# Second graph product by tokens, a new item order in the first stage, and bisection ends formed by both halves with one PE product a round

**Profiler page.** The page is one execution under the profiler, slowest core; times in us unless marked ns, Lnnn a source line. Parts: engine busy times, 40 slices in busy tenths (PEclk is TensorE's granted clock), DMA queues, the critical chain, the costliest instruction groups (busy, mean ns, idle before and its releaser), DMA issues.

```text
span 1099.5 us, 16047 instructions
## 1 busy us (share of the span) xinstructions
PE 708.0 (64%) x3304; PEld 510.1 (46%) x3304; DVE 761.5 (69%) x3701; ACT 486.3 (44%) x1113; POOL 460.1 (42%) x852
## 2 busy tenths in 40 slices
PE   0468667576866762098888889215786159999931
PEld 0346545464554542065555556203453037777621
DVE  2867687776778665147777777676886766666685
ACT  0345344444534431053334335004987016767675
POOL 4003544646355466346666667500000913333234
PEclk9968596777868665588889889557998559999965
DMA  9700100001010000433232332351000000000023
GB/s 261 183 1 1 44 12 33 27 17 41 4 43 14 31 33 25 144 97 99 84 96 89 88 95 84 107 184 56 0 0 0 1 0 1 0 0 0 0 58 95
DMA packets 45621, 58.99 MB, mean 54 GB/s; under 512 B 11307, under 2 KB 28851, under 8 KB 45558
## 3 DMA queue, kind: packets, MB, share of 16 engines
q1 hardware_dynamic: 35222, 34.42, 11.0%
q0 software_dynamic: 10336, 23.89, 6.7%
HBM read 29.99 MB, written 28.29 MB: 53 GB/s over the span
## 4 chain that ended last, share of the span: by engine, by line
DVE 44%; PE 32%; ACT 7%; issue 7%; DMA 2%; POOL 2%; SPq 2%; DVEq 2%; ACTq 0%; POOLq 0%; PEldq 0%
PE bank L624 30%; DVE rec L1377 5%; DVE piv L1375 4%; DVE work L1414 2%; ACT work L1030 2%; ACT work L1103 2%; PE bank L628 2%; POOL placed L554 1%; DVE hs_ L1293 1%; DVE H L1294 1%; DVE vrow L1287 1%; PE bank L633 1%; DVE offd L1289 1%; DVE X L1423 1%; DVE stA L1564 1%
## 5 line engine op out<-in xcount | busy, mean ns | idle before, releaser
L624 PE MATMUL bank<-work,ring 128*128 128x256 f32 (+1 forms) x732 | 225.5, 457 | 11.8 <-DVE work L1714 5.3
L572 POOL DMA_INDIRECT results<-work,result_rows x156 | 150.5, 964 | 103.9 <-DVE work L1414 60.3
L624 PEld LDWEIGHTS bank<-work,ring 128*128 128x128 f32 x732 | 137.0, 199 | 69.8 <-issue 35.9
L554 POOL DMA_INDIRECT placed<-XT,place_rows x128 | 124.6, 973 | 37.9 <-issue 37.9
L911 ACT ACTIVATE work<-bank 128x512 f32<-128x512 f32 x135 | 79.3, 594 | 117.9 <-PE bank L633 96.5
L628 PE MATMUL bank<-C,work 128*128 128x128 f32 x320 | 65.3, 353 | 66.6 <-ACT work L938 26.2
L624 PE MATMUL bank<-H,red 128*128 128x64 f32 x128 | 33.8, 355 | 100.0 <-DVE H L1294 99.9
L594 POOL COPY work<-XT 128x64 f32 x288 | 55.3, 236 | 99.2 <-PE bank L624 84.5
L580 POOL TENSOR_TENSOR X<-X,wide 128x128 f32 x64 | 26.3, 445 | 146.4 <-DVEq L617 146.4
L1714 DVE TENSOR_TENSOR work<-work,slot_gate 128x512 f32<-128x512 f32 x72 | 49.7, 692 | 52.4 <-ACT work L1066 52.4
L628 PEld LDWEIGHTS bank<-C,work 128*128 128x128 f32 x320 | 49.7, 184 | 74.9 <-issue 26.1
(11 more groups left out here) (371 smaller groups left out, 1580.2 us busy)
## 6 DMA issues: line engine op xcount, KB each, us to landing
XT<-placed SPq DMA_DIRECT2D x39, 288.0 KB
total_T<-results SPq DMA_DIRECT2D x16, 512.0 KB, 4.9
placed<-total_T SPq DMA_DIRECT2D x15, 288.0 KB, 3.2
X<-x SPq DMA_DIRECT2D x8, 512.0 KB, 7.4
out<-work SPq DMA_DIRECT2D x16, 256.0 KB, 2.3
results<-work,result_rows POOLq DMA_INDIRECT x156
placed<-XT,place_rows POOLq DMA_INDIRECT x128, 2.3
total_T<-L_ffn_W POOLq DMA_DIRECT2D x1, 1024.0 KB, 6.9
```

Of the source, the lines that this page charges most:

```text
L554: pool.indirect_dma_start(placed, bass.IndirectOffsetOnAxis(at, 0), rows2[p % ROW_BUFS][:, b, :], None) \
L572: pool.indirect_dma_start(results, bass.IndirectOffsetOnAxis(at, 0), work[6 + g % Y_SLOTS][:, j * P:(j + 1) * P], None) \
L624: return nc.tensor.matmul(o, l, r, start=start, stop=stop)
```

**Old kernel.**

- median of three runs: 1102.08 us (1101.41 to 1113.65)
- profiled execution: 1101.28 us, span 1099.5 us
- busy share of the span: PE 64%, DVE 69%, ACT 44%, POOL 42%
- 200 to 300 us (first stage): PE 69.74 us, DVE 74.19 us, ACT 46.59 us, POOL 49.68 us busy; granted clock 0.76
- 500 to 600 us (second stage): PE 86.15 us, DVE 77.56 us, ACT 39.57 us, POOL 62.15 us busy; granted clock 0.89
- scattering on POOL: 128 indirect DMAs, mean 973 ns, 0.3 us of issue ahead of each
- first preparation: DVE works on the expert bias from about 28 to 35 us; the first pair's layer norm is applied from 38.34 us
- chain that ended last: DVE 44%, PE 32%, ACT 7%, issue 7%

**Computes.**

```python
x = x + L0_gnn(layernorm(x), adj)      # 128 graphs x 64 nodes x 128 features
x = x + L0_ffn(layernorm(x))           # top-2 of 8 experts
x = x + L1_gnn(layernorm(x), adj)      # spectral: eigenvectors of a 64 x 64 Laplacian
x = x + L1_ffn(layernorm(x))           # experts chosen per graph, layer norm at the end

def L0_gnn(x, adj):
    conv = lambda x, wl, wn, b: x @ wl + adj @ (x @ wn) + b
    h = relu(conv(x, w1_loop, w1_neigh, b1))
    h = relu(conv(h, w2_loop, w2_neigh, b2))
    return (x + h) * 0.5

def L0_ffn(x):
    top2 = top_k(softmax(x @ gate_w + gate_b), 2)
    return sum over e of weight[e] * (gelu(x @ W1[e] + b1[e]) @ W2[e] + b2[e])

def L1_gnn(x, A):
    U = eigh(normalized Laplacian of A)[1]
    return U @ (relu((U.T @ x) @ W1 + b1) @ W2 + b2)
```

**Change tried.** The second graph convolution is computed per token: `U` forms h times w2_neigh by tokens, `V` forms the bias and h times w2_loop by tokens, and `W` adds the product of the graph matrix with the evacuated `U`. The weights and the bias are halved ahead of time, and one DVE operation adds the rectified result to `X`. Seven Householder steps stand in each pair and eight after the last pair, with the last pair's routing (`END_A`). The first product of a turn signals by itself (`row`); ACT takes the turned matrix and the column out of PSUM (`take`); the root has the square of the pivot in its scale; signs, norms and pivots are kept by step, and the off-diagonal is formed once at the end. In the bisection both halves hand over counts and values, and two matmuls under one signal bring sums to all partitions; the rows are shared out so that a round ends with a group.

```diff
-STEPS_PER_PAIR = STEPS // PAIRS
+STEPS_PER_PAIR = 7
...
+ORDER_A = steps("""
+T1:0 sums:0 G1:0 sq:0 take:0 stat1:0 pos:0 stat1:1 h1:0 h2:0 fold:0 x1a:0 x1a:1 rA:0 aggr1:0 h1:1 cT1:0
+fcopy:0 cG1:0 take:1 sq:1 h2:1 aggr1:1 prob:0 cmp:0 h1:2 h2:2 inv1:0 h1:3 inv1:1 h2:3 x1b:0 h1:4 h2:4
+stat2:0 aggr2:0 h1:5 inv2:0 h2:5 x1b:1 stat2:1 turn:0 G1:1 M1:0 fold:1 T1:1 turn:1 U:0 V:0 exp:0 relu1:0
+fcopy:1 std1:0 sq:2 take:2 cU:0 cG1:1 fcopy:2 std1:1 cT1:1 take:3 sq:3 apply1:0 fcopy:3 relu1:1 sq:4 take:4
+cpre:0 cU:1 fcopy:4 std2:0 sq:5 take:5 apply2:0 fcopy:5 cT2:0 std2:1 take:6 sq:6 apply2:1 fcopy:6 fold:2
+turn:2 M1:1 W:0 fold:3 turn:3 pre:0 U:1 fold:4 turn:4 V:1 W:1 fold:5 T2:0 turn:5 logit:0 aggr2:1 fold:6 T2:1
+cT2:1 turn:6 h1:6 inv2:1 apply1:1 h2:6 logit:1 send:0""")
+END_A = steps("""
+sq:0 h1:0 sums:0 take:0 fold:0 pos:0 turn:0 fold:1 fcopy:0 turn:1 fold:2 h2:0 rA:0 h1:1 h2:1 h1:2 prob:0
+h2:2 cmp:0 h1:3 h2:3 sq:1 take:1 exp:0 fcopy:1 sq:2 take:2 fcopy:2 sq:3 take:3 fcopy:3 sq:4 take:4 cpre:0
+fcopy:4 sq:5 take:5 fcopy:5 take:6 sq:6 turn:2 fold:3 turn:3 pre:0 h1:4 h2:4 h1:5 h2:5 fold:4 turn:4
+counted:0 fold:5 turn:5 fold:6 turn:6 fcopy:6 sq:7 take:7 table:0 h1:6 h2:6 h1:7 h2:7 fold:7 tri:0 send:0
+turn:7 fcopy:7""")
...
+def walk_out(order, ahead, behind, end, item):
+    for name, i in order:
+        if name in ahead:
+            item(name, i, 0)
+    for it in range(PAIRS):
+        for name, i in order:
+            if name in ahead:
+                if it + 1 < PAIRS:
+                    item(name, i, it + 1)
+            elif name in behind:
+                if it:
+                    item(name, i, it - 1)
+            else:
+                item(name, i, it)
+    for name, i in end:
+        item(name, i, PAIRS - 1 if name in behind else PAIRS)
...
-                elif name == "B1":
-                    pe.wait_ge(s["relu1"], n)
-                    transposes(T[i], work[6 + i]).then_inc(s["B1"], 1)
-                elif name == "G2":
-                    pe.wait_ge(s["ctok"], n)
+                elif name == "U":
+                    pe.wait_ge(s["relu1"], n)
                     for k in range(BLOCKS):
-                        last = mm(G[i][:, k * P:(k + 1) * P], work[8 + i][:, k * P:(k + 1) * P], adjT[:])
-                    last.then_inc(s["G2"], 1)
-                elif name == "M2":
-                    pe.wait_ge(s["cG2"], n)
-                    mm(HB[i][:], gw[:, 2, :], work[6 + i][:], stop=False)
-                    mm(HB[i][:], gw[:, 3, :], work[4 + i][:], start=False).then_inc(s["M2"], 1)
-                elif name == "B2":
-                    pe.wait_ge(s["relu2"], n)
-                    transposes(T[i], work[8 + i]).then_inc(s["B2"], 1)
+                        last = mm(G[i][:, k * P:(k + 1) * P], work[6 + i][:, k * P:(k + 1) * P], gw[:, 3, :])
+                    last.then_inc(s["U"], 1)
+                elif name == "V":
+                    pe.wait_ge(s["relu1"], n)
+                    mm(HB[i][:], onesb[0:3, :], b0b[:, EXPERTS:EXPERTS + 1, :].broadcast_to([3, BLOCKS, D]), stop=False)
+                    for k in range(BLOCKS):
+                        last = mm(HB[i][:, k * P:(k + 1) * P], work[6 + i][:, k * P:(k + 1) * P], gw[:, 2, :],
+                                  start=False, stop=False)
+                    last.then_inc(s["V"], 1)
+                elif name == "W":
+                    pe.wait_ge(s["cU"], n)
+                    mm(HB[i][:], adjT[:], work[8 + i][:], start=False).then_inc(s["W"], 1)
...
+                    pe.wait_ge(s["cU"], 2 * p + (3 if p < PAIRS - 1 else 2))
...
                 elif name == "fold":
                     pe.wait_ge(s["h2"], step + 1)
+                    pe.wait_ge(s["take"], step + 1)
                     mm(E[:, NODES:2 * NODES], red[:, 0:2, :], H[:, 0:NODES]).then_inc(s["fold"], 1)
                 elif name == "turn":
                     pe.wait_ge(s["fcopy"], step + 1)
-                    mm(E[:, 0:NODES], H[:, 0:1].broadcast_to([P, P]), red[:, 1, :])
-                    mm(E[:, 2 * NODES:4 * NODES], H[:], AH_Q).then_inc(s["turn"], 1)
+                    mm(E[:, 0:NODES], H[:, 0:1].broadcast_to([P, P]), red[:, 1, :]).then_inc(s["row"], 1)
+                    mm(turned, H[:], AH_Q).then_inc(s["turn"], 1)
...
-            def lower_ends(it):
-                pe.wait_ge(s["lo_set"], it + 1)
-                mm(bank[7][:, 0:1], const("twice"), lo[:, 0:1]).then_inc(s["lo_ps"], 1)
-
             def meeting(it):
                 pe.wait_ge(s["meet"], it)
-                pe.wait_ge(s["lo_in"], it)
-                mm(bank[7][:, P:P + 2 * SECTIONS], const("upper_half"), meet[:]).then_inc(s["met"], 1)
+                mm(bank[7][:, 0:2 * SECTIONS], const("twice"), meet[:, 0:2, :])
+                mm(bank[7][:, 2 * SECTIONS:4 * SECTIONS], const("upper_twice"), meet[:, 2:4, :]).then_inc(s["met"], 1)
...
                 elif name == "sq":
                     act.wait_ge(s["h1"], step + 1)
-                    nc.scalar.activation(hs_[:, 7:8], hs_[:, 2:3], ACT.Sqrt).then_inc(s["sq"], 1)
+                    nc.scalar.activation(norms_[:, step:step + 1], vrow[:, 1:2], ACT.Sqrt, scale=vrow[:, 1:2],
+                                         bias=hs_[:, 1:2]).then_inc(s["sq"], 1)
+                elif name == "take":
+                    act.wait_ge(s["turn"], step + 1)
+                    nc.scalar.activation(hs_[:, 11:12], turned[:, 0:1], ACT.Copy,
+                                         scale=const("below")[:, step:step + 1]).then_inc(s["vcol"], 1)
+                    copy(red[:, 0:3:2, :], turned.rearrange("p (a n) -> p a n", n=NODES)).then_inc(s["take"], 1)
...
                 elif name == "x1b":
-                    dve.wait_ge(s["B2"], n)
+                    dve.wait_ge(s["W"], n)
                     dve.wait_ge(s["x1a"], n)
-                    V_.scalar_tensor_tensor(xs, tile3(T[i][:]), 0.5, xs, ALU.mult, ALU.add) \
-                        .then_inc(s["x1b"], 1)
+                    V_.scalar_tensor_tensor(xs, tile3(HB[i][:]), 0.0, xs, ALU.max, ALU.add).then_inc(s["x1b"], 1)
...
             def next_round(link, it):
                 dve.wait_ge(s["met"], it)
+                link(V_.tensor_copy(both[:], bank[7][:, 0:4 * SECTIONS].rearrange("p (a k) -> p a k", k=SECTIONS)))
+                low_count, low_piv, up_count, up_rec = (both[:, j, :] for j in range(4))
+                V_.tensor_tensor(cnt[:, 0, :], low_count, up_count, ALU.add)
+                link(V_.scalar_tensor_tensor(cnt[:, 1, :], up_rec, b2_join[:], low_piv, ALU.mult, ALU.add))
...
-                for row in range(ROWS_IN_ALL * g // GROUPS0, ROWS_IN_ALL * (g + 1) // GROUPS0):
+                for row in range(ROW_AT[g], ROW_AT[g + 1]):
```

The pointwise part of the new step on DVE:

```diff
                 elif name == "h1":
-                    dve.wait_ge(s["turn"], step + 1)
+                    dve.wait_ge(s["row"], step + 1)
...
-                    V_.tensor_tensor_reduce(out=scrap[:, 0:NODES - 1], in0=vrow[:, 1:NODES],
-                                            in1=vrow[:, 1:NODES], scale=1.0, scalar=1e-30, op0=ALU.mult,
-                                            op1=ALU.add, accum_out=total).then_inc(s["h1"], 1)
...
-                    take_turned()
...
+                    left = vrow[:, 2:max(width, 2) + 1]
+                    V_.tensor_tensor_reduce(out=scrap[:, 0:left.shape[1]], in0=left, in1=left, scale=1.0,
+                                            scalar=1e-30, op0=ALU.mult, op1=ALU.add, accum_out=sigma) \
+                        .then_inc(s["h1"], 1)
```

More of the change, by code:

```diff
@@ L109, in constants @@
     put("upper_half", p[:, None] == p[None, :] + n)
+    put("upper_twice", (p[:, None] >= n) & (p[:, None] - n == p[None, :] % n))
     put("blocks", p[:, None] // n == p[None, :] // n)
@@ L166, with walk @@
 BEHIND_C = ("stat2", "aggr2", "std2", "inv2", "apply2", "xT", "cxT", "mean")
-def walk(engine, order, ahead, behind, item, begin=lambda where, it: None, rolled=True):
+def walk_out(order, ahead, behind, end, item):
[14 more added lines that the diff above has]
+        item(name, i, PAIRS - 1 if name in behind else PAIRS)
+def walk(engine, order, ahead, behind, item, begin=lambda where, it: None):
     def body(it, with_ahead, with_behind, first):
@@ L189, in walk @@
     body(0, True, False, True)
[L190 to L197, removed]
+    with engine.Fori(1, PAIRS - 1) as it:
+        begin("loop", it)
+        body(it, True, True, False)
     begin("last", 0)
@@ L235, in build @@
         table_scrap = [total_T[:, (2 + i) * TILE:(2 + i) * TILE + TABLE0 * EXPERTS] for i in (0, 1, 2)]
-        bias_scrap = [total_T[0:3, (6 + 2 * i) * TILE - 1024:(6 + 2 * i) * TILE] for i in range(2)]
+        N_BIAS = (EXPERTS + 1) * D
+        bias_scrap = [total_T[0:3, 2 * TILE + i * N_BIAS:2 * TILE + (i + 1) * N_BIAS] for i in range(2)]
         W1 = sb("W1", [P, EXPERTS, 2 * HIDDEN])
@@ L556, in send, with item @@
                             .then_inc(s[f"send{p % ROW_BUFS}"], 16)
[L558 removed]
```

(70 more changed lines are left out.)

284 lines of the change are left out of this document (134 added, 150 removed).

**After the run.** Faster: a run takes 7.1% less time than it did.

The changed kernel takes 1022.24 us (median of five runs, 1021.62 to 1027.81), the kernel before, run beside it, 1105.02 us. The ratio is 0.9287, with an interval from 0.9251 to 0.9323. The profiled execution of the changed kernel took 1027.81 us, the longest of the five, so the two profiled spans are only 73.5 us apart (1099.5 and 1026.0 us).

A forecast was written before the change was run, and what follows sets the result against it. The chain of waits through Householder steps was taken to bound the first stage, DVE the expert stage. 1102 - 97 (pairs) + 14 (end) + 2 (preparation) - 11 (expert stage) = 1010 us; stated 1012 us, range 982 to 1046.

The forecast's parts named there:

- the shorter Householder step: First stage: one step falls from about 5.7 us to about 4.5 us, mainly by DVE starting after the turn's first product.
- the chain of waits through one step: First stage: neither PE nor DVE is full, so waits from one Householder step to the next set the pair's period.
- The smaller work of the second graph product: First stage: two transposing groups, a graph product and one evacuation fewer per tile; no time of its own.
- the missing step: First stage: each pair loses one Householder step; seven steps give 32 us if nothing stands in the way.
- The pair: First stage: a pair falls from 47.75 us to 35.5 us; eight pairs save about 97 us.
- collisions: First stage: in-order collisions add something to the 32 us of seven steps; 35.5 us a pair was taken.
- the strongest way to the other side: Fold and turn queue behind long PE products; a pair stays 50 us, total about 1125 us; slower by over 2%: 0.02.
- The end: After the last pair: eight missing steps stand there and the sends begin later, giving back 14 us.
- The longer preparation: Preparation of the kernel: gives back 2 us.
- The expert stage's gain: Bisection, where DVE is the chain: a round's end falls from 3.97 us to about 2 us; six rounds save 11 us.

**Why the prediction held, and which of its steps missed.**

The forecast was 1012 us, from 982 to 1046; the changed kernel takes 1022 us, against 1105 us of the kernel before.

**The main cause: the shorter Householder step.** The prediction said that the chain of waits through one step sets the pair, because neither PE nor DVE is full. For the kernel before that holds. With the old item order, eight steps in a pair and the new graph product, the kernel takes 1040.9 us; with the old step's late start of DVE and its five extra DVE operations put back in it, 1105.7 us. A pair goes from 40.2 to 47.7 us (46.8 us in the kernel before; ACT keeps its part of the new step in this run). From each start of DVE to the next, the eight steps of one pair go from 4.41, 4.68, 4.79, 4.38, 4.59, 5.27, 5.90 and 6.57 us (from 257.79 us) to 5.39, 5.21, 6.05, 5.65, 5.78, 5.36, 6.22 and 8.19 us (from 252.21 us).

A quiet step, one with little other work beside it, takes 5.7 us in the kernel before (DVE's starts at 259.83 and 265.52 us) and 4.05 us in the changed kernel (336.28 and 340.33 us):

```profile
259.83 0.22 DVE L1265 TENSOR_TENSOR vrow<-bank,C 128x63 f32<-128x63 f32 x1
```

About 4.5 us were forecast. After the beginning of the turn, the two products that close a step, DVE starts 0.52 us earlier, as forecast (0.55 us). Its part up to the last operation that prepares the root is 0.66 us shorter (0.5 us were forecast), and the part behind it, up to the result that goes to PE, 0.42 us (0.1 us were forecast; in the kernel before two tile operations stand in between).

In the changed kernel the chain through DVE sets only some of the steps. From 100 to 300 us PE stands idle for DVE's result, first in the kernel before (waited for: us in total, times, longest us):

```profile
PE bank L624 <- DVE H L1294: 52.5, 25, 3.5
```

and in the changed kernel:

```profile
PE bank L653 <- DVE H L1328: 30.3, 17, 2.8
```

That is in 25 of 33 steps before and in 17 of 38 now, counted by the products that take the result. In the other steps PE shows no such wait.

The second cause is the step moved out of the pair: with the eighth step put behind the seven in each pair and none after the last, the changed kernel takes 1046.3 us, and a pair 40.2 instead of 37.6 us.

**The smaller work of the second graph product brought little.** The prediction named it, beside the missing step, as relief for the pair, without a term of its own in the sum. With that work added again (four transposes, a product of 512 columns and two evacuations per tile) the changed kernel takes 1020.1 us, not slower. The clock has a part in that: four products of 512 columns behind one turn take 3.62 us at a granted clock of 0.50 (1.2 GHz) in the changed kernel, and 1.98 us at 1.00 (2.4 GHz) with the work added. With the old product and its waits in the kernel of the old order, a pair takes 40.7 us instead of 40.2 us, and the kernel 1049.4 us instead of 1040.9 us. So the product's new form is a minor part. The prediction did not credit the new order by itself, and at eight steps in a pair it brings nothing: 1046.3 us with it and 1040.9 us with the old one. With seven steps the old order was not run.

The page "Perfetto Trace Analysis" of the Trainium skill, section "Optimization Strategies", says to speed up the engines that block the critical path when the matmul engine idles waiting for others. This case's traces agree: with the old item order and eight steps, PE stands idle for DVE's result for 54.8 us of the 200 us from 100 to 300 us with the old step's parts put back, and for 35.1 us without them, and the kernel is 65 us shorter.

**The pair was mis-sized.** Forecast were 35.5 us, as seven steps of 4.5 us and 3.5 us of collisions. The pair takes 37.6 us; seven quiet steps are 28.4 us (7 times 4.05), so the collisions are about 9.2 us. They stand where tile work is woven in: between 305.11 and 324.08 us three steps take 6.10, 6.66 and 6.21 us. The chain of waits shows them (start us, us, what):

```profile
304.38 5.48 PE bank L653 x16
...
312.09 1.26 DVE hs_ L1317
313.37 1.29 DVE hs_ L1321
...
317.15 6.09 PE bank L653 x12
```

In the first and the third, PE runs long tile products between the turn and the next product of the step (the fold), which queues behind them; in the second, two operations of DVE are stretched beside GpSimd. The forecast had named such a queue on PE as the strongest way to the other side, with a pair of 50 us. It came true in part, and 3.5 us for all collisions was too little. The forecast also started from a pair of 47.75 us; the mean before is 46.8 us. So eight pairs gain 73 us (8 times 9.16 us), not 97 us. (By the forecast's own terms the gain would be 8 times 12.25 us, 98 us, and its sum is 1010 us where 1012 us was stated.)

**The end was mis-sized the other way.** Forecast was that the eight steps after the last pair delay the last scatter by 14 us. From GpSimd's operation that marks the last pair's chosen experts to the last landing it takes 29.1 us instead of 27.9 us, 1.2 us more. GpSimd is still sending the rows of the pair before when the last pair is done. Here is GpSimd's timeline in the changed kernel:

```profile
348.11 1.22 POOL L581 DMA_INDIRECT placed<-XT,place_rows  x1 [0.31 <-issue]
349.35 1.10 POOL L528 TENSOR_TENSOR pairs<-pairs,C 128x512 f32<-128x512 f32 x1
...
356.89 0.30 POOL L554 TENSOR_TENSOR rt<-rt,C 128x64 f32<-128x64 f32 x1 [0.95 <-ACT rt L942]
```

It begins the last sums at once, and it waits 0.95 us for the counts. So the steps run beside work that GpSimd had to do anyway. The longer preparation was right: the first layer norm is applied from 40.02 us instead of 38.34 us, 1.7 us later against 2 us.

**The expert stage's gain came short at the round and was lost beside it.** Forecast were about 2 us left of 3.97 us at the end of a bisection round, and 11 us in all. The round's end shrank to about 2.7 us, but the stretch from the first to the last eviction of a group only from 222.3 to 219.4 us. A round now ends with a group, PE stands in its program order until the counts are there (4.85 us at the round that ends at 541.7 us), and the group that begins the next round had only 7 (in the first round) down to 2 rows of the bisection to keep DVE busy until PE's product came (a wait of 3.28 us behind that round). With 7 to 9 rows given to those groups the stretch is 209.9 us and the kernel takes 1013.1 us. The forecast left out that the new sharing of rows would make a new wait.

The misses partly cancel: 24 us too much for the pairs and 8 us too much for the expert stage stand against 13 us too much taken off for the end. That leaves 19 us, the gap between the forecast gain of 92 us and the 73.5 us between the two profiled executions; the medians lie 83 us apart, and no trace shows the 9 us between the two. That the forecast came within about 10 us of the measured median is in part luck.

**What stays open.** In the changed kernel the late start of DVE by itself costs 0.34 us a pair, about what two executions of the same stage differ by, and the five DVE operations 2.2 us, but together, in the old order with eight steps, 7.5 us. The starts of the steps show a part of the reason. In the changed kernel the late start makes the first three steps of a pair 2.6 us longer and the last three 2.6 us shorter; in the old order, with both parts put back, each step gets longer, by 0.1 to 1.6 us. One thing that gets shorter is the four products of 512 columns behind one turn: with the late start they take 2.93 to 3.06 us in six pairs, without it 3.62 us. The two settings also differ in order and number of steps, and in the granted clock from 100 to 300 us (0.78 in the changed kernel, 0.74 and 0.69 in the old order without and with the old step). Which of these makes the whole more than its parts was not isolated.

**What to carry to other kernels.**

Where a serial recurrence of small operations is woven into heavy tile work, and no engine is full, shorten what lies between two handovers of the recurrence; work taken from an engine that waits in it may bring nothing. Before counting a gain from a shorter synchronization, look at what each engine has to do right behind it: a boundary moved to line up with a group can leave that group without work to cover the next wait. A tail that is charged to the change may already run under another engine's queue.

**What the runs showed of the hardware.**

Two small DVE operations became several times longer beside GpSimd operations on large operands. The timeline of the changed kernel:

```profile
311.94 0.14 DVE L1316 TENSOR_SCALAR signs<-hs_ 128x1 f32<-128x1 f32 x1
...
312.00 1.33 DVE L1317 SCALAR_TENSOR_TENSOR hs_<-hs_,pivots 128x1 f32<-128x1 f32 x1
312.20 1.10 POOL L528 TENSOR_TENSOR pairs<-pairs,C 128x512 f32<-128x512 f32 x1
...
313.37 1.29 DVE L1321 SCALAR_TENSOR_TENSOR hs_<-norms,hs_ 128x1 f32<-128x1 f32 x1
313.38 1.26 POOL L530 TENSOR_TENSOR pairs<-pairs 128x512 f32<-128x512 f32 x1
```

The one-column operation of line 1317 takes 0.15 us in a quiet step (at 337.07 us) and 1.33 us here, that of line 1321 0.22 us (at 337.25 us) and 1.29 us. Together the two put 2.25 us on one step of this pair. The kernel before has the same: two one-column operations of about 0.2 us take 1.15 and 1.22 us at 285.96 and 287.23 us. The page "SBUF — State Buffer" of the Trainium skill, section "SBUF: two separate sides", says that DVE and GpSimd share one pair of ports as an exclusive lock, which a DVE operation with two SBUF inputs can lose to a GpSimd operation that reads SBUF for its whole length. The traces agree with that at the end: each long DVE operation ends when the GpSimd operation beside it does, within 0.1 us (313.33 and 313.30, 314.66 and 314.64). At the start DVE's operation is recorded first, by 0.20 and 0.01 us, so the records do not show which of the two had the ports first.

It was not expected either that a first stage with 10 us more of PE work and 8 us more of ACT work in 200 us keeps its pairs as they are. The granted clock has a part in that. In the changed kernel PE waits 2.41 us for DVE, the next stretch of 6 us (from 241.28 us) has a granted clock of 0.50 (1.2 GHz), and four products of 512 columns that begin in it take 3.62 us. With the work added PE works on ahead of the same place, the clock stays at 1.00 (2.4 GHz), and the four take 1.98 us.
